# One product over four batch tiles at once instead of two halves, and what TensorE runs ahead of it

**Trace summary.** One profiled execution on the slowest core, in us unless ns is written; L12 is line 12 of the kernel. 1 busy time (PEld: TensorE's weight loads), 2 busy tenths in 40 slices (PEclk: granted clock), 3 DMA queues, 4 the chain that ended last, 5 costly groups with the idle time before them and its releaser, 6 DMA issues.

```text
span 525.2 us, 6256 instructions
## 1 busy us (share of the span) xinstructions
PE 517.7 (99%) x2360; PEld 429.7 (82%) x2360; DVE 391.6 (75%) x415; ACT 265.4 (51%) x321; POOL 258.6 (49%) x192
## 2 busy tenths in 40 slices
PE   6999999999999999999999999999999999999998
PEld 6987888887888888888888888888888888888885
DVE  6587988999795967788576687845493599897852
ACT  3584586647357453443546535332324765653363
POOL 5668887798137552140087207857888314200000
PEclk9999999999999999999999999999999999999999
DMA  7948786663976674476199434894399999900000
GB/s 244 359 144 149 161 257 210 153 173 70 224 147 210 123 155 128 85 117 117 41 195 309 138 120 151 262 226 124 105 301 265 195 264 161 209 26 0 1 16 0
DMA packets 51152, 83.14 MB, mean 158 GB/s; under 512 B 7633, under 2 KB 24273, under 8 KB 51122
## 3 DMA queue, kind: packets, MB, share of 16 engines
q0 software_dynamic: 27072, 45.13, 41.7%
q1 hardware_dynamic: 23618, 37.51, 23.0%
q10 hardware_dynamic: 432, 0.11, 0.1%
HBM read 95.29 MB, written 0.00 MB: 181 GB/s over the span
## 4 chain that ended last, share of the span: by engine, by line
PE 95%; DVE 3%; DMA 1%; issue 0%; POOL 0%; ACT 0%
PE PS L1306 77%; PE PS L1496 15%; PE PS L1335 1%; DMA XR<-table,rows 1%; PE PS L1514 1%; DVE XR L1092 1%; PE PS L1474 1%; DVE WO L971 1%; DVE XO L1075 0%; DMA XR<-ints 0%; DVE XR L1144 0%; PE PS L1521 0%; POOL XR L605 0%; DVE XR L1167 0%; PE PS L1314 0%
## 5 line engine op out<-in xcount | busy, mean ns | idle before, releaser
L1306 PE MATMUL PS<-XO,WO 128*128 128x512 f32 (+1 forms) x1872 | 418.4, 385 | 0.8 <-DVE WO L971 0.7
L1306 PEld LDWEIGHTS PS<-XO,WO 128*128 128x128 f32 x1872 | 345.2, 188 | 72.0 <-DVE WO L971 2.5
L746 ACT ACTIVATE WO<-WR 128x1024 fp32r<-128x1024 f32 x85 | 90.1, 1060 | 170.0 <-PE PS L1306 149.6
L971 DVE TENSOR_TENSOR WO<-WR,WO 128x1024 fp32r<-128x1024 f32 x85 | 103.9, 1223 | 93.4 <-ACT WO L746 93.3
L616 POOL DMA_INDIRECT XR<-table,rows x96 | 129.1, 1345 | 65.8 <-issue 28.0
L638 POOL DMA_DIRECT2D WR<-weights x30 | 37.3, 1670 | 72.5 <-DVE WO L971 38.4
L785 ACT ACTIVATE XO<-XR 128x1024 fp32r<-128x1024 f32 (+1 forms) x64 | 66.8, 1047 | 8.5 <-DVE XR L1144 6.8
L702 POOL DMA_INDIRECT XR<-table,rows_rest x32 | 56.3, 1758 | 16.7 <-issue 8.9
L1075 DVE TENSOR_TENSOR XO<-XR,XO 128x1024 fp32r<-128x1024 f32 x48 | 58.5, 1220 | 1.0 <-ACT XO L785 0.9
L1092 DVE STREAM_TRANSPOSE XR<-XR 128x1024 f32<-128x1024 f32 x26 | 55.9, 2152 | 0.0
L1496 PE MATMUL PS<-WO,XO 128*128 128x512 f32 x180 | 42.4, 390 | 0.0
(11 more groups left out here) (103 smaller groups left out, 247.5 us busy)
## 6 DMA issues: line engine op xcount, KB each, us to landing
WR<-weights SPq DMA_DIRECT2D x60, 512.0 KB, 4.5
WR<-weights POOLq DMA_DIRECT2D x39, 512.0 KB, 6.6
XR<-weights SPq DMA_DIRECT2D x11, 512.0 KB, 6.4
XR<-weights POOLq DMA_DIRECT2D x7, 512.0 KB, 11.6
XR<-table,rows POOLq DMA_INDIRECT x110, 4.1
XR<-table,rows_rest POOLq DMA_INDIRECT x32, 6.6
XR<-dense_t SPq DMA_DIRECT2D x3, 32.0 KB, 1.8
XR<-w_dense SPq DMA_DIRECT2D x3, 32.0 KB, 1.8
```

Of the source, the lines that this page charges most:

```text
L746: nc.scalar.activation(w_part(n, 0), raw_part(n), ACT.Copy).then_inc(w_hi, 1)
L971: V_.tensor_tensor(w_part(n, 1), raw_part(n), w_part(n, 0).bitcast(FP32), ALU.subtract).then_inc(w_lo, 1)
L1306: mm = nc.tensor.matmul(PS[:, bank, cols], WO_t[:, slot, ws, i, k, :], XO[:, x0 + k, xs, cols], start=first and k == 0 and n == 0, stop=la ...
```

**Old kernel.**

| | before |
|---|---|
| median of 3 runs | 527.86 us (526.42 to 528.28) |
| profiled execution, its time | 526.97 us |
| its span | 525.2 us |
| TensorE matmuls busy | 517.7 us (99%) |
| VectorE busy | 391.6 us (75%) |
| ScalarE busy | 265.4 us (51%) |
| GpSimd busy | 258.6 us (49%) |
| mean granted TensorE clock | 0.997 of full |
| TensorE's share of the chain that ended last | 95% |

**Computes.**

```python
e = jnp.stack([tbl_0[ids[:, 0]], ..., tbl_7[ids[:, 7]]], axis=1)          # 512 x 8 x 1024
t = jnp.tanh(relu(e[:, not_idx] @ Wn1 + bn1) @ Wn2 + bn2)                 # two fields
iv = e.at[:, not_idx, :].set(t)
v = concatenate([iv[:, pairs[:, 0]], iv[:, pairs[:, 1]]], axis=-1)
fused = relu(v @ W1 + b1) @ W2 + b2                                       # and-pairs, or-pairs
z = (and_out.sum(axis=1) + or_out.sum(axis=1) + einsum('bfh,f->bh', iv, remaining)) / count
h = relu(relu(concatenate([z, dense_ctx], axis=1) @ W_top1 + b_top1) @ W_top2 + b_top2)
y = h @ W_top3
```

**Change tried.** Entry 0 is now computed over all 512 columns, in two parts by k: k-steps 0 and 1 of all four quarters, then k-steps 2 and 3. The features of pairs 0 and 1 (k-steps 0 to 3) of all four tiles are turned ahead of it, those of pairs 2 and 3 between its two parts, and the second field's just ahead of its last quarter. The semaphore counts and the order on ScalarE and VectorE follow that. The tile of ones and the 34 products of it are gone. TensorE's program now begins with 170 instructions without data, each of which adds one to a semaphore that nobody waits for, and then has 10, 6 and 3 products of the identity against itself, 512 columns wide, after the identity is ready and after each pair of tiles.

```diff
 ORDER = [(P1, P2, Q5, Q6, Q7, P4, Q3), (P1, P2, Q5, Q3, Q6, Q7, P4), (P1, P2, Q5, Q6, Q7, P4, Q3)]
 BANK_A, BANK_B = 4, 0
-IDLE_PRODUCTS = 34
+
+EMPTY = 170
+IDLE_PRODUCTS = (10, 6, 3)
 
 
 def bank_of(m):
...
 def x0_done(h, pair):
 
-
-    return 4 * h + pair + 1
+    return 4 * (pair // 2) + 2 * h + pair % 2 + 1
...
-        ones, ones_in = XO[:, 7, 1, 0:256], XR[:, 6, 0, 0:256]
...
-        def x0_bank(pair):
-
+        def x0_bank(h, pair):
+            return PS[:, 2 * h + pair % 2, :].rearrange("p (k b) -> p k b", k=2)
+
+        def x1_bank(pair):
             return PS[:, pair, :].rearrange("p (k b) -> p k b", k=2)
...
             def x0_hi(h, pair):
                 act.wait_ge(x0_turned, x0_done(h, pair))
-                nc.scalar.activation(XO[:, 2 * pair:2 * pair + 2, 0, half_batch(h)], x0_bank(pair), ACT.Copy)\
+                nc.scalar.activation(XO[:, 2 * pair:2 * pair + 2, 0, half_batch(h)], x0_bank(h, pair), ACT.Copy)\
                     .then_inc(x_hi, 1)
 
             def x0_keep(h, pair):
 
                 act.wait_ge(x_lo, x0_done(h, pair))
-                nc.scalar.activation(XR[:, 0, 2 * pair:2 * pair + 2, half_batch(h)], x0_bank(pair), ACT.Copy)\
+                nc.scalar.activation(XR[:, 0, 2 * pair:2 * pair + 2, half_batch(h)], x0_bank(h, pair), ACT.Copy)\
                     .then_inc(x0_raw, 1)
 
-            x0_hi(0, 0)
-            x0_hi(0, 1)
-            x0_keep(0, 0)
-            x0_keep(0, 1)
-            x0_hi(0, 2)
-            x0_hi(0, 3)
-            x0_hi(1, 0)
-            x0_hi(1, 1)
-            x0_keep(0, 2)
-            x0_keep(0, 3)
-            x0_keep(1, 0)
-            x0_keep(1, 1)
-            x0_hi(1, 2)
-            x0_hi(1, 3)
-            x0_keep(1, 2)
-            x0_keep(1, 3)
+            for low in (0, 2):
+                for h in range(2):
+                    x0_hi(h, low)
+                    x0_hi(h, low + 1)
+                for h in range(2):
+                    x0_keep(h, low)
+                    x0_keep(h, low + 1)
...
-            V_.memset(ones_in, 1.0).then_inc(ones_ready, 1)
-            dve.wait_ge(ones_ready, 1)
-            V_.tensor_copy(ones, ones_in).then_inc(ones_ready, 1)
...
             split_w(0)
             split_w(1)
             slot_rows(2, 6).then_inc(rows2_ready, 1)
-            for h in range(2):
-                x0_lo(h, 0)
-                x0_lo(h, 1)
-                if h:
-
-                    for i in range(2):
-                        dve.wait_ge(raw_in[2 + i], 16)
-                        V_.tensor_tensor(WR[:, i, :], WR[:, i, :], WR[:, 2 + i, :], ALU.add).then_inc(t1_sum, 1)
-                x0_lo(h, 2)
-                x0_lo(h, 3)
+            for low in (0, 2):
+                for h in range(2):
+                    x0_lo(h, low)
+                    x0_lo(h, low + 1)
+            for i in range(2):
+                dve.wait_ge(raw_in[2 + i], 16)
+                V_.tensor_tensor(WR[:, i, :], WR[:, i, :], WR[:, 2 + i, :], ALU.add).then_inc(t1_sum, 1)
...
         @block.tensor
         def _(pe):
-            def product(bank, slot, i, x0, first, last, before_k=None, cols=slice(0, B)):
-                for k in range(4):
+            for _ in range(EMPTY):
+                pe.nop().then_inc(empty_done, 1)
+
+            def product(bank, slot, i, x0, first, last, before_k=None, ks=range(4)):
+                for k in ks:
                     if before_k is not None:
                         before_k(k)
                     for n, (ws, xs) in enumerate(((0, 0), (0, 1), (1, 0))):
-                        mm = nc.tensor.matmul(PS[:, bank, cols], WO_t[:, slot, ws, i, k, :], XO[:, x0 + k, xs, cols],
-                                              start=first and k == 0 and n == 0, stop=last and k == 3 and n == 2,
+                        mm = nc.tensor.matmul(PS[:, bank, :], WO_t[:, slot, ws, i, k, :], XO[:, x0 + k, xs, :],
+                                              start=first and k == ks[0] and n == 0, stop=last and k == ks[-1] and n == 2,
                                               skip_group_check=True)
                 return mm
 
@@ -1329,56 +1321,45 @@
                     if then_turn is not None and m == 0:
                         then_turn()
 
-            def turn_rows(rows_, b, k):
+            pe.wait_ge(ident_ready, 1)
+
+            def turn_rows(rows_, b, k, bank):
                 tile = rows_[:, H * b:H * (b + 1)].rearrange("p (c k) -> p k c", k=KT)
                 at = 256 * (k % 2) + P * (b % 2)
-                return nc.tensor.transpose(PS[:, k // 2, at:at + P], tile[:, k, :], ident[:, :].bitcast(FP32))
+                return nc.tensor.transpose(PS[:, bank, at:at + P], tile[:, k, :], ident[:, :].bitcast(FP32))
 
             def keep_running(n):
 
                 for _ in range(n):
-                    nc.tensor.matmul(PS[:, KT - 1, 0:P], ident[:, :], ident[:, :], start=True, stop=True)
-
-
-            pe.wait_ge(ones_ready, 2)
-            for _ in range(IDLE_PRODUCTS):
-                nc.tensor.matmul(PS[:, KT - 1, 0:256], ones[:, 0:P], ones, start=True, stop=True)
-            pe.wait_ge(ident_ready, 1)
-            for b in range(2):
-                pe.wait_ge(x0_in[b], 16)
-                for k in range(4):
-                    turn = turn_rows(flat(ROW_BUF), b, k)
-                    if b and k % 2:
-                        turn.then_inc(x0_turned, 1)
-                keep_running(2)
-            for k in range(4, KT):
+                    nc.tensor.matmul(PS[:, KT - 1, :], ident[:, :], ident[:, :].unsqueeze(1).broadcast_to([P, 4, P]),
+                                     start=True, stop=True)
+
+            def turn_first_field(h, pair):
+
+                if pair > 1:
+                    pe.wait_ge(x0_raw, x0_done(h, pair - 2))
+                for k in range(2 * pair, 2 * pair + 2):
+                    for b in range(2 * h, 2 * h + 2):
+                        turn = turn_rows(flat(ROW_BUF), b, k, 2 * h + pair % 2)
+                turn.then_inc(x0_turned, 1)
+
+            keep_running(IDLE_PRODUCTS[0])
+            for h in range(2):
+                for b in range(2 * h, 2 * h + 2):
+                    pe.wait_ge(x0_in[b], 16)
+                turn_first_field(h, 0)
+                turn_first_field(h, 1)
+                keep_running(IDLE_PRODUCTS[1 + h])
+
+            def turn_second_field():
                 for b in range(2):
-                    turn = turn_rows(flat(ROW_BUF), b, k)
-                if k % 2:
-                    turn.then_inc(x0_turned, 1)
-            keep_running(2)
-
-            def turn_second_half(first):
-
-                for k in range(first, first + 4):
-                    if k % 2 == 0:
-                        pe.wait_ge(x0_raw, x0_done(0, k // 2))
-                    for b in range(2, BT):
-                        pe.wait_ge(x0_in[b], 16)
-                        turn = turn_rows(flat(ROW_BUF), b, k)
-                    if k % 2:
-                        turn.then_inc(x0_turned, 1)
-
-            def turn_second_field(first):
-
-                for k in range(first, first + 4):
-                    if k % 2 == 0:
-                        pe.wait_ge(x0_raw, x0_done(1, k // 2))
-                    for b in range(2):
-                        pe.wait_ge(x1_in[b], 16)
-                        turn = turn_rows(staging(1, 0), b, k)
-                    if k % 2:
-                        turn.then_inc(x1_turned, 1)
+                    pe.wait_ge(x1_in[b], 16)
+                for pair in range(4):
+                    pe.wait_ge(x0_raw, x0_done(pair // 2, 2 + pair % 2))
+                    for k in range(2 * pair, 2 * pair + 2):
+                        for b in range(2):
+                            turn = turn_rows(staging(1, 0), b, k, pair)
+                    turn.then_inc(x1_turned, 1)
...
                 if e == 0:
-                    for i in range(2):
+
+                    for kk in range(2):
+                        pe.wait_ge(x_lo, x0_done(1, kk))
                         for m in range(4):
-                            if i == 0 and m % 2 == 0:
+                            if kk == 0 and m % 2 == 0:
                                 pe.wait_ge(w_lo, m // 2 + 1)
-
-                            def x0_there(k, i=i):
-                                if k % 2 == 0:
-                                    pe.wait_ge(x_lo, x0_done(i, k // 2))
-
-                            mm = product(bank0 + m, m // 2, m % 2, x0, i == 0, True,
-                                         x0_there if m == 0 else None, half_batch(i))
-                            if i == 1:
+                            mm = product(bank0 + m, m // 2, m % 2, x0, kk == 0, kk == 1, ks=range(2 * kk, 2 * kk + 2))
+                            if kk:
                                 mm.then_inc(quarter, 1)
-                            if (i, m) == (0, 1):
-                                turn_second_half(0)
-                            elif (i, m) == (1, 0):
```

(32 more changed lines are left out.)

**Effect.** The edit cost 3.5% of the run time.

The changed kernel takes 546.24 us (median of 10 runs, 545.71 to 547.28) against 527.71 us of the kernel before: a ratio of 1.035, with a 95% interval of 1.033 to 1.037, or 18.5 us more. The range of the prediction ended at 531.6 us.

A forecast was written before the change was run, and what follows sets the result against it. TensorE was taken to bound the kernel from entry 0 on. A 2.7 us later start minus 1.5 us less work gave 1.2 us more, with possible half clock of 0.5 to 2 us; forecast 528.9 us, range 526.6 to 531.6 us.

The forecast's parts named there:

- a condition for them: Head of TensorE's program: the 170 counting instructions do no harm if over by about 9 us, 53 ns each, before tile 1.
- The bad case that was named: Counting instructions at twice 53 ns push everything by several microseconds, about 533 us; slower by over 0.5% had chance 0.27.
- the rest of the sum: Entry 0 on TensorE: start 2.7 us later minus 1.5 us less work, so 1.2 us more.
- The start of the wide entry 0: Entry 0 on TensorE, now needing all four tiles: start moves from 13.94 to about 16.6 us, 2.7 us later.
- its length: Entry 0 on TensorE: 48 wide matmuls 11.0 us plus 32 transposes 3.3 us, 14.3 us at full clock, 1.5 us less.
- The landing of the last tile: Gather of tile 3 before entry 0: issued at 9.03 us, with tile 1's 5.3 us, there at 14.3 to 15 us.
- TensorE's busy stream passes a delay of entry 0 on to the end: From entry 0 on TensorE is busy almost without a gap, so the moment entry 0 ends passes through to program end.
- a stretch at half clock: Before entry 0: longer TensorE idle time may bring half clock back, for 0.5 to 2 us more.

**Why the prediction was wrong.**

**The main cause.** The 170 instructions hold TensorE's program for 25.9 us before its first matmul. With them taken out, and all else of the change left, the kernel took 528.64 us instead of 546.24 us; with them added to the kernel before, and nothing else, it took 547.61 us, where the kernel before took 527.03 us beside it. Nearly the whole loss of 18.5 us is theirs. The prediction had a condition for them ("no harm if they are over by about 9 us, 53 ns each") and took it as met. They took 153 ns each, three times that. This is the step that failed: a price was assumed for which no row had been read, and it was multiplied by 170. The bad case that was named, twice the price and about 533 us, was too low in a second way. With 170 instructions that only waited, at 108 ns each and so about twice the 53 ns, the changed kernel took 539.17 us in one execution, 10.5 us more than without them and not 4: too much of such a head had been put behind the wait for the tiles.

**Where a wrong price could have come from, and how it is read rightly.** The record of such an instruction is 51 ns long, before and after:

```profile
L1325 PEldq EVENT_SEMAPHORE  x6: 51/51/51, 321.8 to 501.8; - x6
```

That row is of the kernel before, where TensorE has six of them on one line, far apart. 170 times 51 ns is 8.7 us, and would have looked harmless. The record leaves out most of the instruction's time: back to back, one starts every 151 ns, and every 16th step takes 181 to 195 ns. The Trainium skill, Perfetto Trace Analysis, in its part "Sequencer-only Instruction (DRAIN, etc)", says that the profiler reports only the execution of such an instruction, and that its fetch and decode, its wait and its push of the semaphore stand outside it. By that rule 51 ns is a lower bound, and the trace agrees, with 51 against 151 ns. The part that this study measured: instructions that only wait for a count that stands already, two waits in each, came every 108 ns, so most of the price is there without any addition to a semaphore. Bare instructions that neither wait nor count were dropped in compilation, so their own price stays open.

**Why all of it reached the end.** It is the place that makes them dear. The same 170, set one before every three matmuls from the second product (entry 1) on, gave 529.23 us, within noise of the 528.64 us without them, and a stretch of 131 matmuls took 29.98 us with and without. At the head of the program nothing is queued on TensorE that could run meanwhile, and TensorE is the engine that is busy from the first large product (entry 0) to the end (its work is 92% of the chain that ended last). The Trainium skill, PSUM — Partial Sum Buffer, in "Engine vs sequencer instructions", has the two kinds apart: a nop runs on the sequencer, a matmul is handed on to an engine with a queue. The runs show what the place is worth here: 17.6 us at the head, and nothing clear of noise behind running matmuls. Of the 21.6 us by which the first matmul came later (26.77 against 5.14 us), 2.7 us were time in which TensorE would have waited for the gathered tiles anyhow (1.47 and 1.21 us of idle time without the instructions), and entry 0 started 18.8 us later (35.88 against 17.05 us).

**What the filling products became.** The 19 products of the identity were put in to keep TensorE running while it waits for tiles. Behind the 170 instructions there was no such wait left: from the first matmul at 26.77 us TensorE ran without a gap until 0.28 us before entry 0, and the products are pieces of the chain that ended last, 4.61 us for the first ten and 1.40 us for the next six. So a part of the 9.1 us between the first matmul and entry 0 is theirs. No run took them out, and entry 0 might then have begun at half clock, so what they cost is not shown.

**What was right, and what was luck.** Without the 170 instructions the rest of the sum can be checked. The start of the wide entry 0 was put at 16.6 us and its length at 14.3 us, with the tiles there at 14.3 to 15 us; it starts at 17.05 us, lasts 14.5 us to 31.6 us, and the last tiles are used at 14.96 us. For this part the sum was 1.2 us more than before, and 1.6 us were measured beside runs of the kernel before (a ratio of 1.003, 1.0004 to 1.0056): later by 3.1 us, shorter by 1.3 us. The landing of the last tile came out right by two misses that cancel: its gather was issued at 8.34 us and not at 9.03 us, and took 6.5 us and not 5.3 us. The sum of 1.2 us on the 527.86 us that were known would give 529.1 us, where the prediction says 528.9 us, which changes nothing. That TensorE's busy stream passes a delay of entry 0 on to the end was right too, to within a microsecond: with 85 of the instructions fewer, entry 0 started 12.7 us earlier (23.20 against 35.88 us) and the span was 12.6 us shorter.

**The clock.** The prediction feared a stretch at half clock around the start of entry 0, for 0.5 to 2 us. In one execution of the kernel without the instructions the clock was at half from about 13 to 16 us, after 1.88 us of idle time, and in another, after 1.47 us, it was not. Entry 0 itself was at full clock in both (24 matmuls in 5.75 and 5.76 us), and it started 0.37 us later in the first. In the changed kernel ten products of the identity took 4.61 us from 26.77 us on, 0.44 us each, and six took 1.64 us a little later, so TensorE began at half speed there, and, with the tiles long landed, in time that counts.

**What stays open.** Between the end of entry 0 and the end of the program the changed kernel is about 0.8 us shorter than the kernel before (20.6 us late at the one, 19.8 us at the other). This was not followed up.

**What to carry to other kernels.**

Price an instruction of the sequencer by the distance from one start to the next where several stand in a row, never by the length of its record, and multiply before you call it small: here 51 ns on record were 153 ns in the program and 25.9 us in sum. Then ask what the engine has queued at that place. Behind a stream of matmuls 170 of them cost nothing that could be measured, and at the head of the engine that sets the time they cost 17.6 us. And ask what a delay does to work that only fills a wait: once the wait is gone, that work stands in the way itself.

**What the runs showed of the hardware beyond that.**

- An instruction on TensorE's sequencer that adds one to a semaphore comes every 151 ns when in a row, with every 16th step of 181 to 195 ns (153 ns in the mean); one that only waits for counts that stand comes every 106 ns, with every 16th step of 136 to 145 ns (108 ns in the mean); both are 51 ns long in the records. The steps were the same in the changed kernel and in the kernel before with the 170 instructions added.
- The granted clock stands at 1.00 in the rows of the first microseconds of the profiles read here, but the first matmuls are slow all the same: in the changed kernel without the 170 instructions ten products of 512 columns took 4.63 us from 5.14 us on, 0.44 us each, which is the 1.2 GHz level, and 0.22 us each is what the later ones take. So the column can't be trusted there, and in one execution it missed a later stretch as well. In the kernel with the 170 instructions behind running matmuls, eight transposes took 1.94 us from 11.42 us on, after 1.56 us of idle time, where they took 1.14 us without them, and the granted clock reads 1.00 throughout. The lengths are the surer reading. The Trainium skill, TensorE: Matmul & The Clock Gate, in Part 1 on the clock gate, has 1.2 GHz as the level at which an idle TensorE begins; the lengths here agree.
- The same program had a stretch at half clock ahead of entry 0 in one execution (a granted clock of 0.71 and 0.50 from 12 to 16 us) and none in another, and entry 0 started 0.37 us apart in the two.
